# A graph-network layer whose node halves run four edge groups behind in place of five

### What does this kernel compute?

```python
edge_in = jnp.concatenate([edges, nodes[receivers], nodes[senders]], axis=-1)
h = jax.nn.relu(edge_in @ We1 + be1)
new_edges = h @ We2 + be2
agg = jax.ops.segment_sum(new_edges, receivers, num_segments=nodes.shape[0])
node_in = jnp.concatenate([agg, nodes], axis=-1)
h2 = jax.nn.relu(node_in @ Wn1 + bn1)
new_nodes = h2 @ Wn2 + bn2
x = _layernorm(x + new_nodes, axis=-1)
```

### What was edited?

`LAG` goes from 5 to 4, so half `h` runs beside edge group `h + 4`, and the first half runs in the first step of the fast path. The number of groups that must have landed before a half's windows are read stays the same (`KNOWN_GROUPS` is 2 in both). Since a half now comes one step earlier, SP waits at each step for the store of the group two before the step's, where it waited for the one three before. Slots are swapped to match, and the one-hot matrix of half 0 is made at the start of VectorE's first step.

```diff
-    LAG = 5
-    KNOWN_GROUPS = LAG - 3
+    LAG = 4
+    KNOWN_GROUPS = LAG - 2
...
-        LAST = (NPAIRS - 1 + LAG) // 2
+        LAST = (NPAIRS + LAG) // 2
...
-                        if s == 0 and not (isinstance(i, int) and i > EPAIRS + 1):
-                            sp.wait_ge(rec_out[1], 16 * (i - 1) + 16 * (isinstance(i, int) and i == EPAIRS + 1))
-                            sp.sem_inc(sp_passed, 1)
-                        elif s == 1 and not (isinstance(i, int) and i > EPAIRS):
-                            sp.wait_ge(rec_out[0], 16 * i)
+                        if not (isinstance(i, int) and i > EPAIRS):
+                            sp.wait_ge(rec_out[s], 16 * i + 16 * (s == 1 and isinstance(i, int) and i == EPAIRS))
                             sp.sem_inc(sp_passed, 1)
                         if load_next:
-                            load_windows(h + 1, first, s, not half_is(i, s, 0))
+                            load_windows(h + 1, first, 1 - s, not half_is(i, s, 0))
...
                         if load_next:
-                            load_x(h + 1, s, not half_is(i, s, 0))
+                            load_x(h + 1, 1 - s, not half_is(i, s, 0))
...
                     if w == 0:
-                        pe.wait_ge(windows_in[1 - s], 16 * BLOCKS * (i - 2 + s))
+                        pe.wait_ge(windows_in[s], 16 * BLOCKS * (i - 1))
...
                         if has_half(i, s, -2):
-                            store_half(h - 2, 1 - s)
+                            store_half(h - 2, s)
...
                         if has_edges(i):
                             note_receivers(i, s)
+                        if half_is(i, s, 0):
+                            make_onehots(0, 0, 0)
                         if has_half(i, s, -1):
-                            add_nodes(h - 1, s, half_is(i, s, 1))
+                            add_nodes(h - 1, 1 - s, half_is(i, s, 1))
...
                         if has_half(i, s, -1):
-                            norm_nodes(h - 1, s, i - 3)
+                            norm_nodes(h - 1, 1 - s, i - 3 + s)
                         if has_half(i, s, 1):
-                            make_onehots(h + 1, s, i - 2)
+                            make_onehots(h + 1, 1 - s, i - 2 + s)
```

More of the change, by code:

```diff
@@ L821, in add_messages @@
                         mm = pe.matmul(ps_nh2[w][:, :].rearrange("p (u b r) -> p b u r", u=U, b=U)[:, b, :, :],
-                                       windows[:, 1 - s, U * w + b, 0:H],
-                                       onehot[:, 1 - s, U * w + b, :].rearrange("p (u r) -> p u r", u=U),
+                                       windows[:, s, U * w + b, 0:H],
+                                       onehot[:, s, U * w + b, :].rearrange("p (u r) -> p u r", u=U),
                                        start=False, stop=(b == U - 1))
@@ L841, in step @@
                         if nodes_too:
-                            pe.wait_ge(x_in[1 - s], 32 * (i - 2 + s))
-                            turn_x(h, 1 - s, first)
+                            pe.wait_ge(x_in[s], 32 * (i - 1))
+                            turn_x(h, s, first)
                         if edges_too and s == 0:
```

### What does the profiler show before the change?

One profiled execution on the slowest core, in us unless ns is written; L12 is line 12 of the kernel. 1 busy time (PEld: TensorE's weight loads), 2 busy tenths in 40 slices (PEclk: granted clock), 3 DMA queues, 4 the chain that ended last, 5 costly groups with the idle time before them and its releaser, 6 DMA issues.

```text
span 949.6 us, 30795 instructions
## 1 busy us (share of the span) xinstructions
PE 889.2 (94%) x8161; PEld 800.6 (84%) x8161; DVE 791.7 (83%) x2784; ACT 447.0 (47%) x888; POOL 637.7 (67%) x612
## 2 busy tenths in 40 slices
PE   0486999999999999999999999999999999999985
PEld 0365899998998998998998989989989989989984
DVE  7803698898888988888988888889889888889887
ACT  0112455555554545545555545555455455555432
POOL 6876677677677667677677776777776776777300
PEclk9876999999999999999999999999999999999998
DMA  3126799889898898898898888898988988988862
GB/s 76 28 62 160 178 223 229 222 220 239 224 227 229 220 232 222 219 236 223 223 228 224 229 226 227 212 242 220 230 224 221 234 226 219 230 225 222 202 163 85
DMA packets 382846, 194.26 MB, mean 205 GB/s; under 512 B 186314, under 2 KB 360450, under 8 KB 382818
## 3 DMA queue, kind: packets, MB, share of 16 engines
q1 hardware_dynamic: 252439, 110.33, 48.5%
q10 hardware_dynamic: 111306, 64.04, 22.4%
q0 software_dynamic: 19072, 19.57, 10.2%
HBM read 142.00 MB, written 51.80 MB: 204 GB/s over the span
## 4 chain that ended last, share of the span: by engine, by line
PE 90%; DVE 3%; issue 2%; DMA 1%; POOL 1%; ACT 1%; SPq 0%; ACTq 0%; DVEq 0%
PE ps_nh L821 19%; PE ps_new L793 17%; PE ps_nh L785 10%; PE ps_msg L766 10%; PE ps_s L717 7%; PE ps_eh L734 5%; PE ps_node L775 4%; PE ps_eh L754 3%; PE ps_eh L748 3%; PE ps_er L705 3%; PE ps_s L748 2%; PE ps_er L726 2%; PE ps_s L707 1%; PE ps_node L665 1%; PE ps_eh L736 1%
## 5 line engine op out<-in xcount | busy, mean ns | idle before, releaser
L597 POOL DMA_INDIRECT edge_recv<-in_x,gather_ids x204 | 215.0, 1054 | 126.3 <-PE ps_s L707 73.1
L601 POOL DMA_INDIRECT sender<-in_x,gather_ids x204 | 227.9, 1117 | 64.1 <-issue 51.3
L606 POOL DMA_INDIRECT edge_recv<-in_x,gather_ids x188 | 192.8, 1025 | 60.9 <-issue 60.2
L821 PE MATMUL ps_nh<-onehot,windows 128*128 128x128 f32 x1568 | 216.3, 281 | 0.0
L821 PEld LDWEIGHTS ps_nh<-onehot,windows 128*128 128x128 f32 x1568 | 189.9, 191 | 11.9
L793 PE MATMUL ps_new<-wn_sb,nhid 128*128 128x64 f32 x1568 | 196.6, 269 | 0.7
L990 ACT ACTIVATE nhid<-ps_nh,bn_c 128x512 f32<-128x512 f32 x196 | 134.4, 687 | 129.5 <-PE ps_nh L821 128.2
L793 PEld LDWEIGHTS ps_new<-wn_sb,nhid 128*128 128x128 f32 x1568 | 190.2, 192 | 1.7 <-ACT nhid L990 1.6
L1252 DVE TENSOR_TENSOR y<-ps_new,xt 128x512 f32<-128x512 f32 x98 | 67.3, 686 | 63.5 <-PE ps_new L793 63.4
L1303 DVE TENSOR_TENSOR onehot<-place,in_block 128x1024 f32<-128x1024 f32 x98 | 120.0, 1224 | 0.0
L785 PEld LDWEIGHTS ps_nh<-node_t,wn_xx 64*128 64x128 f32 x1568 | 95.4, 188 | 21.9 <-issue 17.2
(11 more groups left out here) (117 smaller groups left out, 1264.3 us busy)
## 6 DMA issues: line engine op xcount, KB each, us to landing
windows<-messages SPq DMA_DIRECT2D x784, 65.0 KB
xt<-in_x SPq DMA_DIRECT2D x195, 128.0 KB
out<-res ACTq DMA_DIRECT2D x97, 256.0 KB
messages<-rec ACTq DMA_DIRECT2D x94, 260.0 KB
xwin<-in_x SPq DMA_DIRECT2D x188, 96.0 KB
edge_recv<-in_edge_attr ACTq DMA_DIRECT2D x97, 128.0 KB
rel_b<-rels SPq DMA_DIRECT2D x47, 256.0 KB
edge_recv<-in_x,gather_ids POOLq DMA_INDIRECT x392
```

What stands on the lines that cost most here:

```text
L597: pool.indirect_dma_start(out=edge_recv[:, s, u, D:2 * D], out_offset=None, in_=x, in_offset=bass.IndirectOffsetOnAxis(ap=gather_ids[:, s, ...
L601: pool.indirect_dma_start(out=sender[:, s, u * D:(u + 1) * D], out_offset=None, in_=x, in_offset=bass.IndirectOffsetOnAxis(ap=gather_ids[: ...
L606: pool.indirect_dma_start(out=edge_recv[:, s, u, D:2 * D], out_offset=None, in_=x, in_offset=bass.IndirectOffsetOnAxis(ap=gather_ids[:, s, ...
L821: mm = pe.matmul(ps_nh2[w][:, :].rearrange("p (u b r) -> p b u r", u=U, b=U)[:, b, :, :], windows[:, 1 - s, U * w + b, 0:H], onehot[:, 1 - ...
```

### What were the times without the change?

| what | value |
|---|---|
| time, median of 3 runs | 951.24 us (949.9 to 951.61) |
| profiled execution: its time, its span | 951.49 us, 949.6 us |
| busy share of the span: TensorE matmul, VectorE, ScalarE | 94%, 83%, 47% |
| TensorE busy, 100 to 900 us | 800.0 of 800 us |
| TensorE busy, 50 to 100 us; granted clock there | 38.44 of 50 us; 0.74 |
| TensorE and VectorE busy, 920 to 935 us | 12.78 and 13.95 of 15 us |
| share of the DMA engines, 300 to 600 us | 0.89 |
| SP's waits for the TensorE product that frees a window slot | 16.7 us in 43 waits |

### Faster or slower?

Slower: a run takes 1.1% more time than it did.

The change made the kernel slower: 961.26 us median (959.8 to 963.72, 4 runs) beside 951.42 us (949.9 to 951.65, 4 runs) for the kernel before, a ratio of 1.0111 with a 95% interval of 1.009 to 1.0133. The profiled execution took 961.51 us, with a span of 959.8 us.

A forecast was written before the change was run, and what follows sets the result against it. TensorE was taken to bound the kernel from the fast path's first step to the last edge group, then VectorE; 6.4 us saved at the end less about 3 us at the start gave 948.3 us, range 944 to 965 us.

The forecast's parts named there:

- a store that takes 4 to 5 us costs nothing: Middle: SP's wait for a store issued one step later is free, since windows are used some microseconds after they land.
- the risk in the middle: Middle: the store issued at 305.78 us would have to land before the windows issued at 309.87 us, in 4.1 us.
- 0.3 us are lost at each pair: Middle: stores taking 6 us or more bring windows and x late to TensorE; 47 times, 14 us.
- At the end, minus 6.4 us: End, where VectorE sets the pace: removing the last step, which held nodes alone, saves 6.4 us.
- At the start, plus 3 us: First fast-path step: one half's products add some 5.3 us; TensorE's idle time takes up about 2, about 3 remain.
- The sum: Whole kernel: 6.4 us saved at the end less about 3 at the start, a gain of about 3 us, 948.3 us.
- the 962 us given for the other side: Whole kernel: late stores cost 14 us in the middle, about 962 us; slower by over 0.2% had chance 0.32.

### Why was the prediction wrong?

The prediction forecast a gain of 3 us, and the kernel lost 10. The loss has two main causes, and only one of them is what the change does. Taken away together they gave back 13.1 us of the span (959.8 to 946.7 us): the place of ScalarE's loop 5.5 to 7.2 us, and the wait for a later store 5.9 to 7.6, by which of the two goes first. Put singly into the kernel before, each cost about 4 us of the span.

**The cause that the prediction did not have: the place of ScalarE's loop.** The first step of the fast path now handles a half, so ScalarE's program has nine instructions more ahead of its loop of 68. In the records of the changed kernel the 260th instruction of ScalarE is the issue of the second store of results in the loop, and it comes 0.10 us late in each of 41 turns. In the kernel before the loop ends with the 259th. Behind the late issue on ScalarE is the copy of edge rows that TensorE waits for, so a pair of steps takes 17.64 us in place of 17.52. Nine instructions without work, put ahead of the loop of the kernel before, put the same issue at the 260th place and made that kernel slower by nearly as much in the middle: 776.1 us in place of 770.8, and 954.95 us in place of 951.81 in all. Eight more in the changed kernel put a register instruction there, ahead of a wait for TensorE, and took 5.2 us out of its middle. That the place decides is shown, by four kernels that have the issue there and lose (17.63 to 17.64 us for a pair), and four that do not and do not (17.52 to 17.53). Why it does is not shown. The Trainium skill, on its page "Runtime: NRT & Kernel Launch", section "Instruction fetch mechanics", says that an engine's instructions are fetched in blocks of 256, and that crossing a boundary is "mostly hidden". A loop that lies across such a boundary fits what was measured, if the boundary is at the 260th record, which is not shown; then 0.10 us a turn was not hidden where a store's issue stood there, and none was seen with an instruction ahead of a wait.

**The step that failed: "a store that takes 4 to 5 us costs nothing".** The prediction took the risk in the middle to be all or nothing: either the store lands in time, or 0.3 us are lost at each pair. It read the time that is left from one of the two stores of a pair, the one with 4.1 us until the windows are issued, and in the changed kernel's middle SP waited for none of these. The other store had 3.4 us (issued at 314.11 us, the windows at 317.48, in the kernel before), and SP waited for it 30 times, 1.0 us at most. And such a store did cost: with the later wait put alone into the kernel before, that took 955.77 us beside 950.73. In the middle this was 1.3 us, as the pairs kept their pace but for some late windows, so there "nothing" was nearly right. Twice as much, 2.8 us, was at the start and the end, where the prediction gave the wait no cost. In the changed kernel, the wait taken away (with windows read one group behind, so that other messages are summed) shortened start, middle and end by 3.4, 1.4 and 2.7 us. At the start, SP's fourteen issues behind the store brought x late: TensorE was idle for 1.57 us between 120 and 126 us, and its granted clock was 0.57 from 126 to 130 us; with the wait taken away it was busy throughout, at a clock of 1.00. On the same delay the Trainium skill, page "Perfetto Trace Analysis", section "DMA Instruction — HWDGE (DVE, Sync)", says that waiting for a write to be complete can take surprisingly long when its target is HBM; the trace has a delay of that kind, 4.68 us for 260 KB at 107.48 us, and does not show how much of it is the completion.

**At the end, minus 6.4 us:** right in kind, and not reached. The changed kernel gained 4.0 us: TensorE waited until 936.45 us for rows of x that stood behind the last store in SP's queue. That this store alone made them late is not shown, as with the first rows of x read first SP waited for it as long (0.9 us against 0.7) and the end was 2.8 us shorter. With both costs taken away the end was 7.7 us shorter than in the kernel before.

**At the start, plus 3 us:** it was 7.2. With both costs taken away it was 4.5, so the term was too small by 1.5 us; the wait of TensorE for the first rows of x, to 86.97 us, was not in it, nor were the transposes of x for that half, 0.6 us (60.0 us for all 98). With these rows read first and nothing else changed, the start was 4.0 us shorter, and the kernel took 954.19 us. This is a third part of the loss, which overlaps with the wait's: SP then waited for no store between 80 and 140 us, where it had waited 4.4 us in the changed kernel.

**The sum:** with the wait and the late issue both away, the kernel took 948.34 us, where the prediction had 948.3; its sum was of the right size for the schedule alone, by luck in part, as two errors at the ends (1.5 us and 1.3 us) nearly cancel. The measured time is close to the 962 us given for the other side, and that is luck too: 0.12 us at each pair came from ScalarE's issue, not 0.3 us from late stores.

What is open: the sizes do not add exactly. Taken from the times, ScalarE's late issue is worth 3 us in the kernel before, 7 us in the changed kernel without the wait (955.1 to 948.34 us) and 10 us in the changed kernel itself (961.26 to 951.19 us), the last two measured at different times; in the middle alone it is 5.1 to 5.3 us in all three comparisons. The wait is worth 4 to 8 us in the spans, and most of that difference lies at the start and the end. The changed kernel with x read first and ScalarE's program shifted, which would keep the right sums, was not run.

### What carries over to other kernels?

A step less of distance between a writer and a reader through DRAM was paid here more at the first turns and the last than in the steady loop; read the time that is left for every store of a turn, not for one, and count what stands in the same queue behind the new wait. When each turn of a loop is longer by the same small amount and the wait list says "issue", compare the same instructions in both timelines, and shift the engine's program by a few instructions without work before a cause is looked for in the change. Such a shift is a cheap control for any small difference: here it alone took the changed kernel from 961.26 us back to 951.19, a ratio of 1.0013 to the kernel before, with an interval (0.9989 to 1.0037) that holds 1.

### What did the runs show of the hardware?

The same ScalarE loop, instruction for instruction, ran its turns 0.11 us slower when it began nine instructions later (17.63 against 17.52 us for a pair of steps); in the changed kernel, whose loop began as late, eight instructions more took the pair from 17.64 to 17.53 us. A store of 260 KB to DRAM, in rows of 520 bytes, took 4.68 us from its issue at 107.48 us until SP, which waited for it, went on; the last store, of 41 KB, took 3.20 us at 923.40 us. In the middle, with the DMA engines busy for 0.91 of the time (300 to 600 us), the windows were issued 5.04 us after such a store, and SP had waited 0.7 us of that for it.
